# Queries normed two tiles ahead, x3 summed behind the choice of experts, epsilon on ScalarE, gate in fp32, four slots added on VectorE

## The edit

- The slots: VectorE adds slots 4 to 7 of the first half onto slots 0 to 3 (`add_half`, one 512-column add), and TensorE adds 5 slots there instead of 9. The second half keeps 9.
- The gate: x3 and the gate's weights stay fp32, so the split into two parts of each (`rest_x3`, `gw_hi`, `gw_lo`) and the three products of a chunk fall away, for one fp32 product.
- The epsilon is added on ScalarE (`add_eps`) and no more on GpSimd ahead of its power.
- Queries are loaded and normed one tile further ahead (`nn`), with a fourth buffer; their statistics write to an unused half of a PSUM bank. Before the first step, tile 1's statistics, power, shift and norm are also done.
- Order: on VectorE the gate's maximum goes between the first two mixes, the choice of experts behind the second, then x3, then the rest of the gate's weights; on TensorE the queries are turned in the middle of the step; on ScalarE x3 is normed before the queries. Step 0 makes x3 of its own tile.

```diff
-        gw_hi = sb("gw_hi", [P, DC * E], F32R)
-        gw_lo = sb("gw_lo", [P, DC * E], F32R)
+        gw = sb("gw", [P, DC * E])
...
-        x3T_hi = sb("x3T_hi", [P, DC, P], F32R)
-        x3T_lo = sb("x3T_lo", [P, DC, P], F32R)
+        x3T = sb("x3T", [P, DC, P])
+        x2_more = sb("x2_more", [P, D])
...
-        x2_in = [carve("b", D) for _ in range(2)] + [lent_end[:, 0:D]]
+        x2_in = [carve("b", D) for _ in range(2)] + [lent_end[:, 0:D], x2_more[:, :]]
...
-                wait(sp, x3_made, t.n - 2)
-                sp.dma_start(x2_in[t.r], x2_heads[t.n]).then_inc(x2_loaded[t.r], 16)
+                wait(sp, x3_made, t.n - 3)
+                sp.dma_start(x2_in[t.f], x2_heads[t.n]).then_inc(x2_loaded[t.f], 16)
...
-            def step(cur, x, sh, nx):
+            def step(cur, x, sh, nx, nn):
                 ahead = tile(cur.n + 2)
-                if ahead and ahead.n > 2:
-                    load_x2(ahead)
+                if tile(cur.n + 3) and cur.n > 0:
+                    load_x2(tile(cur.n + 3))
...
-            g.tensor_copy(gw_hi[:, :], gw).then_inc(gw_split, 1)
-            pool.wait_ge(gw_split, 1)
-            g.tensor_tensor(gw_lo[:, :], gw, gw_hi[:, :].bitcast(F32), ALU.subtract).then_inc(gw_split, 1)
...
             def rows_rstds(k, q, x):
 
                 first, last = 0 if q else 1, 2 if x else 1
-                if q:
-                    pool.wait_ge(q_stats, q.n + 1)
-                if x:
-                    pool.wait_ge(x3_stats, x.n + 1)
-                g.tensor_tensor(ve[:, first:last], rows_mv[:, first:last, 1], eps[:, first:last], ALU.add).then_inc(rows_eps, 1)
                 pool.wait_ge(rows_eps, k + 1)
 
                 wait(pool, q_normed, min(k, HS))
-                wait(pool, x3_normed, k - 2)
-                g.tensor_tensor(rstd[:, first:last], ve[:, first:last], half_neg[:, first:last],
+                wait(pool, x3_normed, k - 3)
+                g.tensor_tensor(rstd[:, first:last], rows_ve[:, first:last], half_neg[:, first:last],
                                 ALU.pow).then_inc(rows_rstd, 1)
 
             def scatter(t, first, last):
...
-                if nx or x:
-                    rows_rstds(cur.n + 1, nx, x)
+                if nn or x:
+                    rows_rstds(cur.n + 2, nn, x)
...
             rows_rstds(0, tile(0), None)
+            rows_rstds(1, tile(1), None)
...
             def take_qT(t):
                 act.wait_ge(q_turned, t.n + 1)
+                wait(act, conv_taken, 4 * t.n - 4)
...
+            def add_eps(k, q, x):
+
+                first, last = 0 if q else 1, 2 if x else 1
+                if q:
+                    act.wait_ge(q_stats, q.n + 1)
+                if x:
+                    act.wait_ge(x3_stats, x.n + 1)
+                wait(act, rows_rstd, k)
+                a.activation(rows_ve[:, first:last], rows_mv[:, first:last, 1], ACT.Identity,
+                             bias=eps[:, 0:1]).then_inc(rows_eps, 1)
+
             def norm_q(t):
                 act.wait_ge(rows_shifted, t.n + 1)
-                a.activation(xq, x2_in[t.r], ACT.Identity, bias=shift[:, 0:1], scale=rstd[:, 0:1]).then_inc(q_normed, 1)
+                wait(act, q_turned, t.n)
+                a.activation(xq, x2_in[t.f], ACT.Identity, bias=shift[:, 0:1], scale=rstd[:, 0:1]).then_inc(q_normed, 1)
 
             def norm_x3(t):
-                act.wait_ge(rows_shifted, t.n + 3)
+                act.wait_ge(rows_shifted, t.n + 4)
                 a.activation(rows[t.r][:, 0:D], x3[t.p], ACT.Identity, bias=shift[:, 1:2],
                              scale=rstd[:, 1:2]).then_inc(x3_normed, 1)
 
-            def round_x3(t):
+            def take_x3T(t):
                 act.wait_ge(x3_turned, t.n + 1)
-                a.copy(x3T_hi[:, :, :], misc_b[:, 0:D].rearrange("p (c n) -> p c n", c=DC)).then_inc(x3T_hi_ready, 1)
+                a.copy(x3T[:, :, :], misc_b[:, 0:D].rearrange("p (c n) -> p c n", c=DC)).then_inc(x3T_ready, 1)
 
...
-                if nx:
-                    q_statistics(nx)
+                if nn:
+                    q_statistics(nn)
                 if x:
                     x3_statistics(x)
-                if nx:
-                    norm_q(nx)
-                if x:
-                    norm_x3(x)
+                if nn or x:
+                    add_eps(cur.n + 2, nn, x)
                 if nx:
                     take_qT(nx)
                 if x:
-                    round_x3(x)
+                    norm_x3(x)
+                if nn:
+                    norm_q(nn)
+                if x:
+                    take_x3T(x)
 
             take_attT(B - 1)
             q_statistics(tile(0))
+            add_eps(0, tile(0), None)
             norm_q(tile(0))
             take_qT(tile(0))
+            q_statistics(tile(1))
+            add_eps(1, tile(1), None)
+            norm_q(tile(1))
...
+            def add_half(t):
+
+                dve.wait_ge(conv_taken, t.n * 4 + 2)
+                v.tensor_tensor(z[0][:, 0:4 * GP], z[0][:, 0:4 * GP], z[0][:, 4 * GP:8 * GP], ALU.add).then_inc(half_added, 1)
...
-            def rest_x3(t):
-                dve.wait_ge(x3T_hi_ready, t.n + 1)
-                v.tensor_tensor(x3T_lo[:, :, :], misc_b[:, 0:D].rearrange("p (c n) -> p c n", c=DC),
-                                x3T_hi[:, :, :].bitcast(F32), ALU.subtract).then_inc(x3T_lo_ready, 1)
-
...
-            def gate_weights(t):
+            def gate_choice(t):
                 chain = Chain(dve, gate_vec, t.n * GATE_LINKS)
...
+                return chain
+
+            def gate_weights(t, chain):
...
+            def step(cur, x, sh, nx, nn):
+                mix(cur, 0)
                 if sh:
-                    rest_x3(sh)
-                mix(cur, 0)
+                    gate_maximum(sh)
                 mix(cur, 1)
                 if sh:
-                    gate_maximum(sh)
+                    chain = gate_choice(sh)
+                if x and x.n > 0:
+                    make_x3(x)
+                if sh:
+                    gate_weights(sh, chain)
+                add_half(cur)
                 if cur.n == HS - 1:
                     rest_x(units[0])
                 if nx and nx.n > 1:
                     toep_diag(nx)
                     make_kv(nx, 0)
-                if x:
-                    make_x3(x)
-                if sh:
-                    gate_weights(sh)
                 mix(cur, 2)
-                if nx or x:
-                    shift_rows(cur.n + 1, nx, x)
+                if nn or x:
+                    shift_rows(cur.n + 2, nn, x)
                 if sh:
                     place_rows(sh)
                 if nx and nx.n > 1:
...
                 if x:
                     name_rows(x)
                 mix(cur, 3)
+                if cur.n == 0:
+                    make_x3(cur)
 
...
+            shift_rows(1, tile(1), None)
...
             def add_slots(t, lc):
-                pe.wait_ge(conv_taken, t.n * 4 + 2 * lc + 2)
+                if lc == 0:
+                    pe.wait_ge(half_added, t.n + 1)
+                else:
+                    pe.wait_ge(conv_taken, t.n * 4 + 4)
 
                 wait(pe, x3_made, t.n)
-                for s in range(SLOTS):
+                slots_left = [s for s in range(SLOTS) if lc == 1 or s < 4 or s == 8]
+                for s in slots_left:
                     ins = mm(sums[:, lc * P:(lc + 1) * P], z[lc][:, s * GP:(s + 1) * GP], ident[:, :],
-                             start=(s == 0), stop=(s == SLOTS - 1), skip_group_check=True)
+                             start=(s == slots_left[0]), stop=(s == slots_left[-1]), skip_group_check=True)
                 ins.then_inc(sums_done, 1)
 
             def turn_x3(t):
...
             def gate(t):
-                pe.wait_ge(x3T_lo_ready, t.n + 1)
+                pe.wait_ge(x3T_ready, t.n + 1)
                 for c in range(DC):
-                    ins = three(gates, (x3T_hi[:, c, :], x3T_lo[:, c, :]),
-                                (gw_hi[:, c * E:(c + 1) * E], gw_lo[:, c * E:(c + 1) * E]), c == 0, c == DC - 1)
+                    ins = mm(gates, x3T[:, c, :], gw[:, c * E:(c + 1) * E], start=(c == 0), stop=(c == DC - 1),
+                             skip_group_check=True)
                 ins.then_inc(gate_done, 1)
...
                 if sh:
                     gate(sh)
-                if x:
+                if x and x.n > 0:
                     add_slots(x, 1)
+                if nx and cur.n > 0:
+                    turn_q(nx)
                 if cur.n > 0:
                     conv(cur, 2)
                     conv(cur, 3)
                 if sh:
                     rank(sh)
                 add_slots(cur, 0)
-                if nx:
+                if cur.n == 0:
+                    add_slots(cur, 1)
                     turn_q(nx)
                 if x:
                     turn_x3(x)
...
```

(53 more changed lines are left out.)

## The computation

```python
def _L0_xattn_ref(k, v, q, ssm_kernel, D, head_dim):
    ...
    kv = jnp.einsum('bhil,bhjl->bijhl', k_, v_)
    kv_f = jnp.fft.rfft(kv, n=fft_size)
    kernel_f = jnp.fft.rfft(ssm_kernel, n=fft_size)
    y = jnp.fft.irfft(kv_f * kernel_f, n=fft_size)[..., :L]
    out = y + kv * D[None, None, None, :, None]
    out = jnp.einsum('bijhl,bhil->bjhl', out, q_)
...
    scores = jax.nn.softmax(x @ gate_w.T, axis=-1)
    topk_w, topk_ids = lax.top_k(scores, TOP_K)
    topk_w = topk_w / (topk_w.sum(-1, keepdims=True) + 1e-20)
...
    out = out + _swiglu(x, sw13, sw2)
...
    x = x + _L0_attn_ref(_layernorm(x, axis=-1), ...)
    x = x + _L0_xattn_ref(ctx_2048, ctx_2048, _layernorm(x, axis=-1), L0_xattn_ssm_kernel, L0_xattn_D, 8)
    x = x + _L0_ffn_ref(_layernorm(x, axis=-1), L0_ffn_gate_w, ...)
```

## The kernel as it stood

| | before |
|---|---|
| time, median of 3 runs | 684.31 us (683.89 to 684.94) |
| time of the profiled execution | 683.7 us |
| its span in the profile | 682.0 us |
| TensorE (PE) busy in the span | 640.5 us, 94% |
| VectorE (DVE) busy | 476.1 us, 70% |
| ScalarE (ACT) busy | 396.9 us, 58% |
| GpSimd (POOL) busy | 422.6 us, 62% |
| PE's share of the chain that ended last | 73% |

### One profiled run, no edit

How to read it: one execution, slowest core, us unless ns; L and a number is a source line. 1 busy time by engine, 2 the same in 40 slices (tenths; PEclk the granted TensorE clock), 3 DMA queues, 4 the chain that set the end, 5 groups by cost and what they waited for, 6 DMA issues and landing times.

```text
span 682.0 us, 16371 instructions
## 1 busy us (share of the span) xinstructions
PE 640.5 (94%) x4646; PEld 591.6 (87%) x4646; DVE 476.1 (70%) x1490; ACT 396.9 (58%) x1231; POOL 422.6 (62%) x462
## 2 busy tenths in 40 slices
PE   3899999999999799999999899999999999999994
PEld 3788888888888588888887899999999999999993
DVE  3798899899897467787786665666666666666551
ACT  2677777777777244444544545666666666666541
POOL 6545535635643217777777764787877777777724
PEclk9899999999999799999999999999999999999997
DMA  3294232232231214555555459988888888888797
GB/s 119 64 314 128 80 105 72 80 105 65 87 95 53 77 57 156 184 168 169 173 166 169 142 121 191 188 144 144 144 137 136 137 137 138 136 138 138 106 211 97
DMA packets 76867, 89.88 MB, mean 132 GB/s; under 512 B 10888, under 2 KB 70920, under 8 KB 76296
## 3 DMA queue, kind: packets, MB, share of 16 engines
q0 software_dynamic: 25728, 34.42, 29.6%
q1 hardware_dynamic: 51080, 54.71, 28.4%
HBM read 45.62 MB, written 47.65 MB: 137 GB/s over the span
## 4 chain that ended last, share of the span: by engine, by line
PE 73%; DMA 7%; ACT 6%; DVE 6%; issue 4%; POOL 4%; SPq 0%; POOLq 0%; DVEq 0%; ACTq 0%
PE bank L1587 9%; PE bank L1406 6%; PE bank L1487 6%; PE bank L1407 6%; PE bank L1408 6%; PE bank L1578 4%; PE bank L1463 4%; PE bank L1653 4%; PE bank L1623 4%; DMA out_x<-routed_sum 3%; PE bank L1501 3%; PE bank L1433 2%; PE bank L1458 2%; PE bank L1470 2%; DVE keys_split L1057 2%
## 5 line engine op out<-in xcount | busy, mean ns | idle before, releaser
L769 POOL DMA_INDIRECT routed_sum<-scratch x75 | 116.7, 1556 | 34.1 <-ACT scratch L958 12.4
L721 POOL DMA_INDIRECT routed_rows<-scratch,slots x96 | 96.7, 1007 | 28.8 <-issue 28.8
L1240 DVE SCALAR_TENSOR_TENSOR scratch<-scratch,bank 128x176 f32<-128x176 f32 x112 | 44.6, 398 | 85.7 <-ACT scratch L934 85.7
L934 ACT ACTIVATE scratch<-bank 128x176 f32<-128x176 f32 x144 | 45.8, 318 | 92.0 <-PE bank L1408 90.8
L1406 PE MATMUL bank<-wu_hi,xT_hi 128*128 (+1 forms) x288 | 93.9, 326 | 0.4 <-issue 0.4
L1407 PE MATMUL bank<-wu_lo,xT_hi 128*128 (+1 forms) x288 | 93.1, 323 | 0.0
L1408 PE MATMUL bank<-wu_hi,xT_lo 128*128 (+1 forms) x288 | 92.8, 322 | 0.0
L843 ACT ACTIVATE scratch<-bank,nmax 128x128 f32<-128x128 f32 x256 | 71.8, 390 | 18.2 <-DVE nmax L1084 17.8
L1587 PE MATMUL bank<-ident,scratch 128*128 128x128 f32 x576 | 73.5, 283 | 2.3 <-DVE scratch L1177 2.3
L1587 PEld LDWEIGHTS bank<-ident,scratch 128*128 128x128 f32 x576 | 68.7, 196 | 3.1 <-issue 2.5
L769 POOL DMA_INDIRECT out_x<-scratch x37 | 57.5, 1554 | 15.9 <-ACT scratch L958 5.8
(11 more groups left out here) (197 smaller groups left out, 1743.8 us busy)
## 6 DMA issues: line engine op xcount, KB each, us to landing
scratch<-routed_rows SPq DMA_DIRECT2D x112, 136.5 KB, 2.7
scratch<-in_w_up SPq DMA_DIRECT2D x16, 396.0 KB, 3.3
scratch<-in_w_dn SPq DMA_DIRECT2D x16, 288.0 KB, 3.8
routed_sum<-pad_row SPq DMA_DIRECT2D x2, 2176.0 KB, 12.4
scratch<-in_x SPq DMA_DIRECT2D x32, 128.0 KB, 2.1
out_x<-routed_sum POOLq DMA_DIRECT2D x8, 512.0 KB, 10.4
scratch<-in_ctx_t SPq DMA_DIRECT2D x16, 192.0 KB, 3.0
routed_rows<-pad_row SPq DMA_DIRECT2D x17, 136.5 KB, 4.8
```

The lines of the kernel that those rows point to most:

```text
L721: g.indirect_dma_start(xs, bass.IndirectOffsetOnAxis(ap=slots[:, t.r * 8 + k:t.r * 8 + k + 1], axis=0), rows[t.r], None).then_inc(x_scatte ...
L769: g.indirect_dma_start(targets[b % ARRAYS], bass.IndirectOffsetOnAxis(ap=ids, axis=0), y_out[u.x % Y_BUFS], None, compute_op=ALU.add).then ...
```

## Measured

The edit saved 0.88% of the run time.

The kernel after takes 677.36 us (676.98 to 677.72) against 684.12 us of the kernel before on the same chip (the median with one more run of it than stood in the table): ratio 0.9912, 95% interval 0.989 to 0.9934, 6.8 us or 0.9% faster. The profiled execution has a span of 676.0 us against 682.0.

The account below looks back on a forecast made before the run. GpSimd was taken to become the limit at about 8.7 us a step; 5.6 + 1.8 - 2.0 = 5.4 us gained gave 678.9 us, between 675.0 and 683.0, with chances 0.85 faster, 0.07 the same, 0.08 slower.

Parts of the forecast that it names:

- What limits: Middle stage: GpSimd, 8.84 us of work and issue gaps a step, becomes the limit in steps 3 to 15 instead of TensorE.
- TensorE's relief: TensorE, middle stage: four of 18 slots fewer save 0.93 us, the gate's smaller product perhaps 0.2; it would want about 8.0.
- GpSimd's step: Steps 3 to 15: without the epsilon add and most of the 0.30 us wait, about 8.7 us; 13 times 0.43 is 5.6.
- off the path: VectorE, middle stage: gains the 512-column add, loses the gate's rest, about 0.3 us net on 7.15, without delaying the kernel.
- The two steps ahead of them: Steps 1 and 2, with hardly any scatters: gain about 0.9 us each, 1.8 us together.
- The late start: First step: VectorE makes tile 1's shift before its first mix, which then comes 2.0 us later, a loss.
- The sum: Whole kernel: 5.6 + 1.8 - 2.0 = 5.4 us gained.
- The way to a slower kernel that was named: Middle stage: the new order's longer loop holds steps above 9.14 us; at 9.2, 685.3 us; chance of slower 0.08.
- The end: After the middle stage: the gain passes through the last scatter (399.92) and first routed block's load, awaited by TensorE until 408.90.

## Looking back

### Why the prediction was right in direction and size, and which steps failed

- **What limits.** The forecast was that TensorE's relief of about 1.1 us a step would not be had in full, because GpSimd, with a power and six indirect stores a step, was nearly as full as TensorE and would become the limit. That is what happened, and it is the main cause of the outcome: GpSimd's step, power to power, fell from 9.14 to 8.46 us and has no wait left in it. ScalarE's result, for which the power would wait, is there 0.63 us ahead of it. With the epsilon add (0.27 us) put back on GpSimd and nothing else changed, the step was 8.73 us and the kernel took 0.9961 of the kernel before, where the change takes 0.9912.
- **TensorE's relief.** The forecast took four slots as 0.93 us off TensorE, the gate's smaller product as 0.2, and GpSimd's bound as what keeps most of it back. With all nine slots back on TensorE the step was only 8.58 us (TensorE busy for all of it), so the four slots brought 0.12 us a step. Their use is that TensorE stays under GpSimd's 8.46. The gate was worth 0.33 us on TensorE: with nine slots, the step was 8.91 us with its three products and the epsilon on GpSimd, 8.58 with one product and the epsilon on ScalarE, TensorE full in both.
- **VectorE, mis-sized and not quite off the path.** The forecast was 0.3 us more work a step, off the path. It was 0.5 (7.65 us busy against 7.15). GpSimd, the engine that limits, never waits for it, but VectorE's new 512-column add stretches one scatter of GpSimd by 0.17 us in each step. With nine slots back on TensorE and that add gone, no scatter is stretched.
- **GpSimd's step, mis-sized and miscounted.** The forecast was 8.7 us, 0.43 us less than before, in 13 steps. It measured 8.46, which is 0.68 us less: the wait for ScalarE went to nothing, and a scatter that took 1.27 us before takes 1.13. There are only 11 such steps in a row. 11 times 0.68 is 7.5 us, where 5.6 was forecast; 11 times 0.43 had been 4.7.
- **The two steps ahead of them, mis-sized.** 0.9 us each was forecast, as both were held to have hardly any scatters. That is so for the first, which went from 8.70 us (245.71 to 254.41, from power to power) to 7.67. The second has five scatters and went from 9.14 us only to 9.08, as its power took 1.25 us and its first scatters start late. Sum 1.1 us in place of 1.8.
- **The late start: too small, and for the wrong reason.** The forecast charged 2.0 us because VectorE makes tile 1's shift ahead of its first mix. At the first power for two sets of rows, ahead of all the gains, the kernel is 3.1 us late (248.77 against 245.71). But with that shift put behind the first two mixes, which then start at 234.82 in place of 237.00, this power was still at 248.70, and the time did not change. It comes from the rest of the new order: with the three other parts in the old order it was at 246.45. What the trace shows is the turn of tile 1's queries on TensorE, for which ScalarE waits 6.24 us, with all its work for that power behind it. The turn comes at 244.80 in place of 240.19. In the new order 28 slot instructions, 5.67 us, stand ahead of it, where 18 in 3.87 us stood before. TensorE had idled 5.07 us before these slots, and its granted clock was 0.50 of full (1.2 GHz of 2.4) in 239 to 242. That the place of the turn alone makes the delay was not tried.
- **What the sum did not have.** In the profile before, one step takes 10.17 us (281.82 to 291.99), with a load of the context in the chain that landed after 4.95 us. The next takes 8.68, with GpSimd never waiting, so the two cost 0.6 us more than two usual steps. The kernel after has no such step. That is 0.6 us of the difference between these two profiles; whether every execution of the kernel before has it is not known.
- **The sum, and the luck in it.** Up to the end of the 11 steps the two profiles give -3.1 + 1.1 + 7.5 + 0.6 = 6.1 us. The forecast was -2.0 + 1.8 + 5.6 = 5.4. It came this near in part because misses of both signs offset each other.
- **The order.** The way to a slower kernel that was named (a longer loop in the new order) did not come. With the order kept and slots, gate and epsilon undone, the step was 8.91 us and the time that of the kernel before (ratio 1.0002). With the old order and the other three parts the ratio was 0.992, not told apart from the change, at a step of 8.65 us. Beside those three parts the order saves 0.2 us a step, as one scatter is stretched less, and gives 2.3 us back at the start.
- **The end.** The gain was forecast to pass to the end because the first routed block waits for the last scatter. That scatter starts 6.66 us earlier, and the matmul of that block 7.1 us earlier (401.79 against 408.90); TensorE's wait of 0.81 us there is gone. But TensorE's matmuls ahead of it start 6.2 us earlier too (397.94 against 404.15), so scatters and TensorE now arrive together, and the chain of the profile after runs through TensorE there, not through the scatter. Later TensorE waits 1.43 us for another routed block. The spans of the two profiles differ by 6.0 us and the medians by 6.8.

### What to carry to other kernels

Count an engine's occupancy by the distance between two of its marks, gaps of issue included: GpSimd showed 7.05 us busy in a step of 9.14 us and was within 0.30 us of being the limit. When the busiest engine is relieved by 1 us, the gain is the distance to the next one. A small instruction on that one (0.27 us of a step here) is then worth more than four matmul slots on the first (0.12 us of a step). Before moving work to VectorE beside a full GpSimd, look at where its operations with two inputs in SBUF stand against GpSimd's starts.

### What the runs showed of the hardware

A GpSimd instruction that starts while VectorE is in an operation with two tensor inputs in SBUF takes longer by about the rest of that operation. One that starts in a VectorE operation that reads one of its inputs from PSUM (`bank` in the rows, as the mixes do) does not. In the kernel before:

```profile
305.19 0.55 DVE L1173 TENSOR_TENSOR scratch<-bank,lent_rest 128x384 f32<-128x384 f32 x1
305.44 0.96 POOL L721 DMA_INDIRECT routed_rows<-scratch,slots  x1 [0.30 <-issue]
306.33 0.82 DVE L390 TENSOR_TENSOR scratch<-scratch 128x640 f32<-128x640 f32 x1
306.70 1.27 POOL L721 DMA_INDIRECT routed_rows<-scratch,slots  x1 [0.30 <-issue]
```

The scatter at 305.44 starts in a mix with 0.30 us left and takes 0.96 us, as do the scatters that start in no VectorE operation; 25 scatters of the middle stage start in a mix's product, and none is stretched. The one at 306.70 starts in a product from 306.33 to 307.15: 0.31 more, with 0.45 us left. With the three parts in the old order it is 1.32 us, 0.36 more, with 0.49 left (311.34; 311.14 to 311.83). With the gate in three products it is 1.44 us, 0.48 more, with 0.61 left (298.40; 298.32 to 299.01). With nine slots on TensorE, so without the 512-column add, no scatter of a step is stretched. Each time the extra is the rest less about 0.13 us. So undoing the gate, which puts 0.35 us onto VectorE, cost 0.32 us a step through a collision on GpSimd, and not by its own length.

The Trainium skill (GPSIMD Engine Reference, § 1 Specifications) says that GpSimd shares its SBUF interfaces with VectorE and that the contention is with instructions in a two-port mode or with two SBUF inputs. The traces agree: the stretched scatters start in operations with two SBUF inputs and take 0.31 to 0.48 us longer. The Trainium skill (SBUF — State Buffer, § SBUF: two separate sides) calls the shared pair an exclusive lock that whoever starts first holds for the whole instruction. The traces agree where VectorE is first, but for the 0.13 us. In the other direction they show no wait: in the kernel after, the 640-column product of VectorE that starts inside a scatter takes 0.81 us, and 0.82 where GpSimd is idle (at 249.60):

```profile
308.72 1.04 POOL L713 DMA_INDIRECT routed_rows<-scratch,slots  x1 [0.19 <-issue]
...
308.94 0.81 DVE L390 TENSOR_TENSOR scratch<-scratch 128x640 f32<-128x640 f32 x1
```
